# Inverse roots of the norms and chains computed on GpSimd, with its transfers planned tile by tile

## The chip, the cores and the metric

The kernel runs on one core of one Trainium2 chip. Five engines work side by side, each through its own queue in order: TensorE (PE, its weight loads shown as PEld), VectorE (DVE), ScalarE (ACT), GpSimd (POOL) and SyncE (SP, which issues DMAs). They wait for each other on semaphores. The metric is the device time of one execution in microseconds, less is better.

## What is computed

Two transformer layers over 32 sequences of 256 tokens with 128 features (8192 tokens), float32. Cut to what matters:

```python
xn = _layernorm(x)                                   # eps 1e-5
x = x + attention0(xn) + ffn0(xn)                    # attention over the 16 heads of one token; top-2 of 8 experts + a shared one
xn = _layernorm(x)
x = x + attn1(xn) + ffn1(xn)                         # ffn1: clip(xn + top-2 of 14 experts)

def attn1(x):                                        # "the chain"
    x1 = x + conv(_ln(x, ln_conv))
    h = _ln(x1, ln_attn);  q, k, v = h @ Wq.T, h @ Wk.T, h @ Wv.T
    x2 = x1 + cumsum(cumsum(q) / n * k) / n * v
    return x2 + gelu(_ln(x2, ln_boom) @ Wb.T) @ Wu.T
```

Each layer norm needs 1 / sqrt(variance + eps) for every token, and a shift, minus the mean times that root. In attn1 there are three: the first, on a tensor that is normalized already, takes a second root from the first one's ("again"); the two others are those of the chain.

## The kernel before, in words

Tokens lie 128 to a tile, 4 tiles to a chunk of 512 tokens, 16 chunks. `x_all` and `xn_all` hold all tokens in SBUF. The work falls into stages.

- **Norms.** Four batches of chunks in layer 0, five in layer 1 (`BATCHES`), written (layer, batch). DVE computes mean and variance per tile (L1301, L1304), then the inverse root of the whole batch at once, 8 to 16 columns on 128 partitions, one per tile: `inverse_root` (L1266 to L1273) makes a first guess with an integer operation and takes three Newton steps, 11 instructions, and the shift (L1308) is one more. Then ACT (L1113), or DVE for two batches (L1313), normalizes the chunks. For layer 1 DVE computes the second root, `norm_again`, from L1322 on.
- **Routing.** Five routes (`ROUTES`): two in layer 0 of 8 chunks each, three in layer 1 of 8, 5 and 3. PE computes the logits, DVE the top two experts and each token's places in a table sorted by expert (`place`, the places `pos_u` at L1389).
- **Scatter.** POOL writes the normalized tokens of a route to DRAM (`xs`) in the order of experts, by indirect DMA, two per tile (L820): 64, 64, 64, 40 and 24 of them.
- **Blocks.** SP loads 256 sorted tokens at a time (`xb<-xs`), once all of a route's scatter has landed, and the expert's weights; PE transposes them (L847, tile M), multiplies (L923, L931, L953), ACT applies the activations and copies the results out (L1157), which are stored to `ys`. There are 39, 39, 45, 33 and 25 blocks (segments 0 to 4).
- **Gather and mix.** POOL fetches the two results of each token (L833, two DMAs per tile, 8 per chunk), DVE adds them with their weights (L1489).
- **Attention of layer 0**, chunk by chunk: PE projects, DVE multiplies and reduces (L1442, L1446, L1463, L1472, 2.3 us each on 2048 columns), ACT takes the exponential, DVE adds the result to `x_all` (L1426).
- **Chains of layer 1**, for pairs of chunks, 23 steps on PE, ACT and DVE in two lanes: pairs 0, 1, 2, 3, 4, 6 in lane 0, pairs 5 and 7 in lane 1, which uses attention's memory. A lane does one pair after another. Steps 3 and 13 end in statistics on DVE (L1528, L1531), the inverse root of 8 columns and the shift (L1534); ACT waits for them to normalize (L1215, steps 4 and 14). Routes 2 and 3 use lane 0's PSUM banks: they begin when two and four pairs of that lane are done (`LANE_GAP`); route 4 begins when attention is done.

The order of every engine's instructions is fixed when the program is built. `plan()` names each stage with its engine, a cost in microseconds, a due value and the stages that it needs; `Plan.orders()` plays them through with these costs, takes on each engine the ready stage with the lowest due value, and notes the order. Attention chunk c has due values from 10 c on; the others are placed between them by `NORM_AT`, `ROUTE_AT`, `BLOCKS_AT`, `CHAIN_AT` and `MIX_AT`. On the chip an engine then runs its list strictly in this order, whatever the true times are. POOL is the exception: its list is `POOL_ORDER`, written out by hand in whole scatters and whole chunks of gathers:

```python
POOL_ORDER = ([("scatter", 0), ("scatter", 1)] + [("gather", 0, c) for c in range(0, 8)] + [("scatter", 2)]
              + [("gather", 0, c) for c in range(8, 16)] + [("scatter", 3)] + [("gather", 1, c) for c in range(0, 8)]
              + [("scatter", 4)] + [("gather", 1, c) for c in range(8, 16)])
```

In the plan a scatter costs 10.2 per chunk, a chunk's gather 10.2, and a stage on another engine that needs one starts 2.2 later (`AFTER`). A chain's step 3 costs 6.5 on DVE and step 13 8.0; a norm of n tiles costs 0.27 n + 2.7, a second root 2.9.

Of the kernel before, what the change touches and what calls it, by code (L numbers as in the profile page):

```python
# [10 lines left out]
I32 = mybir.dt.int32  # L11
# [4 lines left out]
P = 128  # L16
# [119 lines left out]

POOL_ORDER = ([("scatter", 0), ("scatter", 1)] + [("gather", 0, c) for c in range(0, 8)] + [("scatter", 2)]
# [29 lines left out]
class Plan:  # L167
# [4 lines left out]
    AFTER = {"PE": 0.25, "ACT": 0.2, "DVE": 0.15, "POOL": 2.2}  # L172
# [60 lines left out]
def plan():  # L233
# [8 lines left out]
    for layer, batch in NORMS:  # L242
# [3 lines left out]
        p.stage("DVE", "norm", ("norm", layer, batch), 0.27 * n + 2.7, at, *needs)  # L246
        for c in chunks:
            engine = normed(layer, c)[0]
            p.stage(engine, "apply" if engine == "ACT" else "norm", ("apply", layer, batch, c),
                    1.6 if engine == "ACT" else 1.1, at + 0.1, ("DVE", ("norm", layer, batch)))  # L250
        if layer:
            p.stage("DVE", "norm", ("again", layer, batch), 2.9, at + 0.6)
# [83 lines left out]
    for r, (layer, chunks, _) in enumerate(ROUTES):  # L336
        first, n = SEG_BASE[r], SEG_BLOCKS[r]
        for j in range(n + 2):
# [8 lines left out]
            if j < n:  # L347
                p.stage("PE", "blocks", ("bx", b), 0.25, at, ("POOL", ("scatter", r)), (("PE", ("bx", b - XB_RING)), 4),
# [18 lines left out]
    for i, (what, *at) in enumerate(POOL_ORDER):  # L367
        if what == "scatter":
            r = at[0]
            p.stage("POOL", "pool", ("scatter", r), 10.2 * len(ROUTES[r][1]), i, ("DVE", ("place", r)))  # L370
        else:
            n, r = MIX_ORDER.index(tuple(at)), route_of(*at)
            p.stage("POOL", "pool", ("gather", *at), 10.2, i,
                    (("ACT", ("bs", SEG_BASE[r] + SEG_BLOCKS[r] - 1)), 2.5),
                    *([("DVE", ("mix", *MIX_ORDER[n - ROWS_RING]))] if n >= ROWS_RING else []))
    for layer, c in MIX_ORDER:
        a = MIX_AT[layer]
        at = between(a[0:2], c, 8) if c < 8 else between(a[2:4], c - 8, 8)
        p.stage("DVE", "mix", ("mix", layer, c), 2.8 + 1.2 * layer, at, ("POOL", ("gather", layer, c)),
# [3 lines left out]
    for pair in range(CHUNKS // 2):  # L383
# [19 lines left out]
        for u in range(2):  # L403
            c = 2 * pair + u
            chain("ACT", 0, u, 1.3, ("DVE", ("chain", pair, 0)), ("DVE", ("again", 1, batch_of(1, 2 * pair + 1))),
# [4 lines left out]
        p.stage("DVE", "chain%d" % lane, ("chain", pair, 3), 6.5, at(3), one("PE", 2, 0), one("PE", 2, 1))  # L410
        for u in range(2):
            chain("ACT", 4, u, 1.6, ("DVE", ("chain", pair, 3)))
# [9 lines left out]
        p.stage("DVE", "chain%d" % lane, ("chain", pair, 13), 8.0, at(13), one("PE", 12, 0), one("PE", 12, 1))  # L422
        for u in range(2):
            chain("ACT", 14, u, 1.6, ("DVE", ("chain", pair, 13)))
# [31 lines left out]
def two_layers(nc, x, small, narrow, cols, wgu0, wd0, w1, w2, out):  # L456
# [8 lines left out]
    with ctx:  # L465
# [45 lines left out]
        newton = sb("newton", [P, BATCH])  # L511
        few = sb("few", [P, 10, GROUP_TILES])
# [95 lines left out]

        rstd_ready = sem("rstd_ready")
# [1027 lines left out]
```

## Time and profile before

| | |
|---|---|
| median of 3 runs | 1402.96 us (1401.47 to 1404.55) |
| the profiled execution, its own time | 1406.68 us |
| its span in the trace | 1404.9 us |
| busy: PE, DVE, ACT, POOL | 1103.5, 1099.7, 673.0, 610.1 us |
| mean granted clock of PE, share of full speed | 0.89 |

The span runs from the first instruction to the last; some 1.8 us lie around it. A busy PE is not PE at its peak, since matmuls are pipelined. Busy shares are means over stages with different limits, so the stretches have to be read one by one.

### The profile page before, as it was taken

To read this page: it belongs to the slowest core of one execution; us is meant where nothing else is said; L and a number is where in the kernel's file an instruction comes from. 1 tells how busy PE (TensorE), PEld (TensorE's weight loads), DVE (VectorE), ACT (ScalarE), POOL (GpSimd) and SP (SyncE) were. 2 spreads that over 40 slices of the span, in tenths; PEclk is the share of its full clock that TensorE was granted. 3 is DMA by queue.
4 is the path that set the end of the run, shared out by engine and by line. 5 is a ranking of instruction groups with operands and counts; after the bars stand their busy time and mean duration, and the time that the engine had idled before them with its cause. 6 is when DMAs were issued, how large, how long until landed. Compare 5 with 4: busy or idle time off the path is not lost.

```text
span 1404.9 us, 19062 instructions
## 1 busy us (share of the span) xinstructions
PE 1103.5 (79%) x5629; PEld 810.1 (58%) x5629; DVE 1099.7 (78%) x2116; ACT 673.0 (48%) x1424; POOL 610.1 (43%) x539
## 2 busy tenths in 40 slices
PE   4852689999988897777554989897578987899991
PEld 3542477776676774545431767576446666566760
DVE  6699599999889999998997789798888885553123
ACT  3350355445445644453333586766344744484550
POOL 4277788205363300000778874000787720772005
PEclk9965899999999999877686999998779998899996
DMA  9611476555474310000111645342226651153362
GB/s 327 278 46 47 121 232 188 164 173 165 146 223 134 110 50 8 1 0 0 47 44 55 173 134 148 102 122 84 68 81 190 170 157 42 63 140 106 107 184 64
DMA packets 203604, 164.85 MB, mean 117 GB/s; under 512 B 36430, under 2 KB 182222, under 8 KB 203374
## 3 DMA queue, kind: packets, MB, share of 16 engines
q1 hardware_dynamic: 137118, 104.33, 25.3%
q0 software_dynamic: 16384, 33.59, 8.1%
q10 hardware_dynamic: 50000, 25.73, 6.2%
q8 instruction: 46, 0.75, 0.2%
q14 instruction: 56, 0.46, 0.1%
HBM read 104.54 MB, written 59.01 MB: 116 GB/s over the span
## 4 chain that ended last, share of the span: by engine, by line
PE 46%; POOL 16%; DVE 10%; issue 8%; DMA 8%; ACT 7%; SPq 4%; POOLq 0%; ACTq 0%; DVEq 0%
POOL xs L820 14%; PE M L953 9%; PE M L923 7%; DMA xb<-xs 7%; PE M L931 3%; PE M L847 3%; PE A L982 2%; PE C L1080 2%; PE C L888 2%; PE C L847 2%; PE C L1059 2%; POOL rows L833 2%; PE A L1012 1%; DVE att_work L1446 1%; ACT xn_all L1113 1%
## 5 line engine op out<-in xcount | busy, mean ns | idle before, releaser
L820 POOL DMA_INDIRECT xs<-xn_all,pos_u x256 | 304.8, 1191 | 487.4 <-DVE pos_u L1389 410.6
L833 POOL DMA_INDIRECT rows<-ys,pos_u x256 | 290.3, 1134 | 284.4 <-DMA ys<-yb 161.3
L953 PE MATMUL M<-w_ring,act_b 128*128 128x128 f32 x1448 | 210.2, 290 | 8.6 <-ACT xbT L1139 8.6
L923 PE MATMUL M<-xbT,w_ring 128*128 128x256 f32 x724 | 197.5, 397 | 12.3 <-ACT xbT L1139 12.2
L953 PEld LDWEIGHTS M<-w_ring,act_b 128*128 128x128 f32 x1448 | 184.1, 196 | 38.1 <-issue 24.4
L923 PEld LDWEIGHTS M<-xbT,w_ring 128*128 128x128 f32 x724 | 133.4, 200 | 43.8 <-issue 16.3
L1442 DVE TENSOR_TENSOR att_work<-att_work 128x2048 f32<-128x2048 f32 x64 | 144.8, 2286 | 0.1
L1463 DVE TENSOR_TENSOR att_work<-att_work 128x2048 f32<-128x2048 f32 x64 | 144.9, 2283 | 0.0
L1446 DVE TENSOR_REDUCE att_work<-att_work 128x256 f32<-128x2048 f32 x64 | 144.1, 2277 | 0.0
L1472 DVE TENSOR_REDUCE att_work<-att_work 128x128 f32<-128x2048 f32 x64 | 142.6, 2250 | 0.0
L1157 ACT COPY yb<-M 128x256 f32<-128x256 f32 x181 | 67.3, 372 | 151.6 <-PE M L953 150.8
L847 PE MATMUL M<-sm,xb 128*128 128x128 f32 x362 | 76.4, 294 | 73.9 <-DMA xb<-xs 73.3
L1148 ACT ACTIVATE act_b<-M,b_ring 128x256 f32<-128x256 f32 x206 | 86.3, 470 | 66.1 <-PE M L923 66.0
L847 PEld LDWEIGHTS M<-sm,xb 128*128 128x128 f32 x362 | 46.2, 147 | 119.6 <-DMA xb<-xs 105.5
L847 PE MATMUL C<-sm,chain_work 128*128 128x128 f32 x192 | 37.5, 336 | 75.0 <-ACT chain_work L1215 39.1
L1139 ACT COPY xbT<-M 128x256 f32<-128x256 f32 x181 | 67.2, 371 | 59.6 <-PE M L847 58.9
L931 PE MATMUL M<-xbT,w_ring 128*128 128x256 f32 x312 | 82.9, 389 | 5.1 <-DVE act_b L1417 5.0
L847 PEld LDWEIGHTS C<-sm,chain_work 128*128 128x128 f32 x192 | 27.5, 172 | 83.3 <-ACT chain_work L1215 43.1
L1489 DVE SCALAR_TENSOR_TENSOR xn_all<-rows,w_pair,xn_all 128x128 f32<-128x128 f32 x128 | 36.5, 347 | 39.3 <-DMA rows<-ys,pos_u 38.7
L1417 DVE TENSOR_TENSOR act_b<-act_b,M 128x512 f32<-128x512 f32 x78 | 53.2, 682 | 16.8 <-PE M L931 15.5
L1144 ACT ACTIVATE act_b<-M 128x512 f32<-128x512 f32 x78 | 46.6, 597 | 37.7 <-PE M L923 37.0
L982 PE MATMUL A<-wqkv,att_work 128*128 128x384 f32 x128 | 59.1, 547 | 5.4 <-DVE att_work L1432 3.9
(259 smaller groups left out, 1995.4 us busy)
## 6 DMA issues: line engine op xcount, KB each, us to landing
w_ring<-w SPq DMA_DIRECT2D x206, 128.0 KB
xb<-xs SPq DMA_DIRECT2D x181, 128.0 KB
ys<-yb ACTq DMA_DIRECT2D x181, 128.0 KB
w_ring<-wgu SPq DMA_DIRECT2D x78, 256.0 KB
xs<-rows SPq DMA_DIRECT2D x20, 640.0 KB, 9.7
w_ring<-wd SPq DMA_DIRECT2D x78, 128.0 KB
x_all<-x SPq DMA_DIRECT2D x8, 512.0 KB, 12.0
xs<-xn_all,pos_u POOLq DMA_INDIRECT x256, 2.2
```

Of the source, the lines that this page charges most:

```text
L820: pool.indirect_dma_start(xs[group], bass.IndirectOffsetOnAxis(ap=pos_u[:, s, t:t + 1], axis=0), xn_all[:, t, :], None).then_inc(scattered ...
L833: pool.indirect_dma_start(rows[:, n % ROWS_RING, t, s, :], None, ys[r], bass.IndirectOffsetOnAxis(ap=pos_u[:, s, at:at + 1], axis=0))\
L847: last = nc.tensor.transpose(bank[:, t * P:(t + 1) * P], tile, ident)
L923: last = nc.tensor.matmul(M1[:, f * BT:(f + 1) * BT], w_ring[:, slot, f * P:(f + 1) * P], xbT[:, b % 2, :], start=True, stop=True)
L931: last = nc.tensor.matmul(M2[:, f * BT:(f + 1) * BT], w_ring[:, slot, F + f * P:F + (f + 1) * P], xbT[:, b % 2, :], start=True, stop=True)
L953: last = nc.tensor.matmul(bank[:, t * D:(t + 1) * D], act_b[:, b % 2, f, t * P:(t + 1) * P], w_ring[:, slot, 2 * F + f * D:2 * F + (f + 1) ...
L982: nc.tensor.matmul(bank[:, 0:QKV], xT[:, t * P:(t + 1) * P], wqkv[:, :], start=True, stop=False)
L1148: last = nc.scalar.activation(act_b[:, b % 2, f, :], M1[:, f * BT:(f + 1) * BT], ACT.Gelu, bias=b1_ring[:, b % W_RING, f:f + 1])
L1442: made[t % 2] = L.mark(v.tensor_tensor(prod[t % 2], q, k, ALU.mult))
L1446: summed[t % 2] = L.mark(v.reduce_sum(score[:, t, :, :], prod[t % 2], axis=AX.X))
L1463: made[t % 2] = L.mark(v.tensor_tensor(prod_v[t % 2], p, w, ALU.mult))
L1472: summed[t % 2] = L.mark(v.reduce_sum(att[:, t, :].rearrange("p (h d) -> p h d", d=DH), prod_v[t % 2], axis=AX.X))
```

## The change

The roots and shifts of six of the nine norms (all but those in `DVE_ROOTS`), all five second roots, and both roots of all eight chains move from DVE to POOL. The new code takes four instructions for a Newton step on POOL where DVE takes three: 14 instructions for an inverse root, 2 for a shift. Each is linked: it waits for the one in front. DVE raises a semaphore after the statistics (`stats_ready`, `x2_stats`), POOL waits for it, computes, and raises the one that ACT waits for as before. POOL gets buffers of its own for the steps. POOL's list now comes from the plan: scatters and gathers are stages of one tile (two DMAs, 2.9 each) in the old order among themselves, and the roots (3.0 each, due before everything) go between them wherever the plan finds the statistics ready.

```diff
+DVE_ROOTS = ((0, 0), (0, 1), (1, 4))
...
-    AFTER = {"PE": 0.25, "ACT": 0.2, "DVE": 0.15, "POOL": 2.2}
+    AFTER = {"PE": 0.25, "ACT": 0.2, "DVE": 0.15, "POOL": 0.2}
...
-        p.stage("DVE", "norm", ("norm", layer, batch), 0.27 * n + 2.7, at, *needs)
+        own = (layer, batch) in DVE_ROOTS
+        p.stage("DVE", "norm", ("norm", layer, batch), 0.27 * n + (2.7 if own else 0.4), at, *needs)
+        if not own:
+            p.stage("POOL", "roots", ("root", layer, batch), 3.0, -99, ("DVE", ("norm", layer, batch)))
+        rooted = ("DVE", ("norm", layer, batch)) if own else ("POOL", ("root", layer, batch))
...
-            p.stage("DVE", "norm", ("again", layer, batch), 2.9, at + 0.6)
+            p.stage("POOL", "roots", ("again", layer, batch), 3.0, -98, rooted)
...
-                p.stage("PE", "blocks", ("bx", b), 0.25, at, ("POOL", ("scatter", r)), (("PE", ("bx", b - XB_RING)), 4),
+                p.stage("PE", "blocks", ("bx", b), 0.25, at, (("POOL", ("scatter", r, chunks[-1] * TILES + TILES - 1)), 4.0), (("PE", ("bx", b - XB_RING)), 4),
...
-            p.stage("POOL", "pool", ("scatter", r), 10.2 * len(ROUTES[r][1]), i, ("DVE", ("place", r)))
+            for c in ROUTES[r][1]:
+                for t in range(TILES):
+                    p.stage("POOL", "pool", ("scatter", r, c * TILES + t), 2.9, i, ("DVE", ("place", r)))
...
-            p.stage("POOL", "pool", ("gather", *at), 10.2, i,
-                    (("ACT", ("bs", SEG_BASE[r] + SEG_BLOCKS[r] - 1)), 2.5),
-                    *([("DVE", ("mix", *MIX_ORDER[n - ROWS_RING]))] if n >= ROWS_RING else []))
+            for t in range(TILES):
+                p.stage("POOL", "pool", ("gather", *at, t), 2.9, i,
+                        (("ACT", ("bs", SEG_BASE[r] + SEG_BLOCKS[r] - 1)), 2.5),
+                        *([("DVE", ("mix", *MIX_ORDER[n - ROWS_RING]))] if n >= ROWS_RING else []))
...
-        p.stage("DVE", "mix", ("mix", layer, c), 2.8 + 1.2 * layer, at, ("POOL", ("gather", layer, c)),
+        p.stage("DVE", "mix", ("mix", layer, c), 2.8 + 1.2 * layer, at, (("POOL", ("gather", layer, c, TILES - 1)), 2.0),
...
-        p.stage("DVE", "chain%d" % lane, ("chain", pair, 3), 6.5, at(3), one("PE", 2, 0), one("PE", 2, 1))
+        p.stage("DVE", "chain%d" % lane, ("chain", pair, 3), 3.9, at(3), one("PE", 2, 0), one("PE", 2, 1))
+        p.stage("POOL", "chain%d" % lane, ("chain", pair, 3), 3.0, -99, ("DVE", ("chain", pair, 3)))
...
-        p.stage("DVE", "chain%d" % lane, ("chain", pair, 13), 8.0, at(13), one("PE", 12, 0), one("PE", 12, 1))
+        p.stage("DVE", "chain%d" % lane, ("chain", pair, 13), 5.4, at(13), one("PE", 12, 0), one("PE", 12, 1))
+        p.stage("POOL", "chain%d" % lane, ("chain", pair, 13), 3.0, -99, ("DVE", ("chain", pair, 13)))
...
+            def inverse_root(y, var, n):
+                g = nc.gpsimd
+                v_eps, step = pool_eps[:, 0:n], pool_newton[:, 0:n]
+                L.link(g.tensor_scalar(v_eps, var, EPS, None, ALU.add))
+                L.link(g.tensor_scalar(y.bitcast(I32), v_eps.bitcast(I32), -0.5, ROOT_GUESS, ALU.mult, ALU.add))
+                for _ in range(ROOT_STEPS):
+                    L.link(g.tensor_tensor(step, y, y, ALU.mult))
+                    L.link(g.tensor_tensor(step, step, v_eps, ALU.mult))
+                    L.link(g.tensor_scalar(step, step, -0.5, 1.5, ALU.mult, ALU.add))
+                    L.link(g.tensor_tensor(y, y, step, ALU.mult))
+            def shift_of(shift, mean, rstd):
+                L.link(nc.gpsimd.tensor_tensor(shift, mean, rstd, ALU.mult))
+                return nc.gpsimd.tensor_scalar(shift, shift, -1.0, None, ALU.mult)
...
+            def chain(pair, k):
+                lane, turn = lane_turn(pair)
+                m = chain_memory[lane]
+                pool.wait_ge(x2_stats[lane], turn * 2 + (1 if k == 3 else 2))
+                inverse_root(m.rstd[:, :], m.mv[:, :, 1], 2 * TILES)
+                shift_of(m.shift[:, :], m.mv[:, :, 0], m.rstd[:, :]).then_inc(x2_normed[lane], 1)
...
-            for what, *at in POOL_ORDER:
+            for what, *at in ORDER["POOL"]:
...
-                    L.link(last)
-                    inverse_root(m.rstd[:, :], m.mv[:, :, 1], 2 * TILES)
-                    v.scalar_tensor_tensor(m.shift[:, :], m.mv[:, :, 0], -1.0, m.rstd[:, :], ALU.mult, ALU.mult)\
-                        .then_inc(x2_normed[lane], 1)
+                    last.then_inc(x2_stats[lane], 1)
```

## Rows read from the trace of the kernel before

**Rows 1.** The page's busy times: us, share of span, instructions.
```profile
PE 1103.5 (79%) x5629; PEld 810.1 (58%) x5629; DVE 1099.7 (78%) x2116; ACT 673.0 (48%) x1424; POOL 610.1 (43%) x539
```

**Rows 2.** Windows: stretch, length, busy us (PE, PEld, DVE, ACT, POOL), clock, DMA.
```profile
60.00:1146.00 1086.00, 860.69 (x4426) 636.42 (x4427) 960.54 (x1552) 528.71 (x1093) 508.99 (x424) 0.88 0.38 108
1044.00:1363.00 319.00, 284.67 (x1508) 206.17 (x1509) 174.16 (x527) 174.26 (x409) 134.06 (x126) 0.95 0.46 129
1146.00:1405.00 259.00, 205.93 (x1063) 146.07 (x1061) 106.39 (x422) 122.74 (x286) 86.18 (x88) 0.90 0.36 103
```

**Rows 3.** Timeline (start, us, operation): last attention add, last block copy.
```profile
1146.40 0.69 DVE L1426 TENSOR_TENSOR x_all<-x_all,AY 128x512 f32<-128x512 f32 x1 [6.20 <-PE AY L989]
...
1363.05 0.37 ACT L1157 COPY yb<-M 128x256 f32<-128x256 f32 x1 [0.61 <-PE M L953]
```

**Rows 4.** Timeline, PE: first block behind scatters 0, 2, 3; idle in brackets.
```profile
157.99 0.69 PE L847 MATMUL M<-sm,xb 128*128 128x128 f32 x2 [13.78 <-DMA xb<-xs]
...
771.12 0.69 PE L847 MATMUL M<-sm,xb 128*128 128x128 f32 x2 [17.72 <-DMA xb<-xs]
...
1043.17 0.69 PE L847 MATMUL M<-sm,xb 128*128 128x128 f32 x2 [5.95 <-DMA xb<-xs]
```

**Rows 5.** Timeline, DVE: the first work after its two long dry spells.
```profile
164.55 0.69 DVE L1432 TENSOR_TENSOR att_work<-att_work,A 128x512 f32<-128x512 f32 x1 [15.28 <-PE A L1020]
...
779.14 1.14 DVE L1489 SCALAR_TENSOR_TENSOR x_all<-rows,w_pair,x_all 128x128 f32<-128x128 f32 x4 [16.47 <-DMA rows<-ys,pos_u]
```

**Rows 6.** Timeline, DVE: three roots' first rows and the rows behind.
```profile
76.42 0.17 DVE L1268 TENSOR_SCALAR var_eps<-mv_all 128x16 f32<-128x16 f32 x1
...
78.81 0.68 DVE L1432 TENSOR_TENSOR att_work<-att_work,A 128x512 f32<-128x512 f32 x1
...
449.16 0.17 DVE L1322 TENSOR_TENSOR again_all<-rstd_all 128x16 f32<-128x16 f32 x1
...
451.95 0.69 DVE L1417 TENSOR_TENSOR act_b<-act_b,M 128x512 f32<-128x512 f32 x1
...
478.43 0.17 DVE L1268 TENSOR_SCALAR var_eps<-ch_mv 128x8 f32<-128x8 f32 x1
...
480.73 0.68 DVE L1417 TENSOR_TENSOR act_b<-act_b,M 128x512 f32<-128x512 f32 x1
```

**Rows 7.** Timeline, POOL and DVE: POOL's set-up arithmetic, one DVE row beside.
```profile
24.52 2.16 POOL L795 TENSOR_TENSOR chain_work<-chain_work 1x1024 f32<-1x1024 f32 x1
24.73 1.99 DVE L1273 SCALAR_TENSOR_TENSOR rstd_all<-newton,rstd_all 128x16 f32<-128x16 f32 x1
26.75 1.03 POOL L796 CAST bias_parts<-chain_work 1x1024 bf16<-1x1024 f32 x1
...
29.08 0.45 POOL L800 TENSOR_TENSOR rows<-rows 14x128 f32<-14x128 f32 x1
```

**Rows 8.** Timeline, POOL and DVE in scatter 0: transfers beside a DVE product.
```profile
82.45 0.96 POOL L820 DMA_INDIRECT xs<-xn_all,pos_u  x1 [0.30 <-issue]
83.10 2.28 DVE L1442 TENSOR_TENSOR att_work<-att_work 128x2048 f32<-128x2048 f32 x1
83.72 2.49 POOL L820 DMA_INDIRECT xs<-xn_all,pos_u  x1 [0.30 <-issue]
```

**Rows 9.** The page's groups (busy us, mean ns): DVE's two large products.
```profile
L1442 DVE TENSOR_TENSOR att_work<-att_work 128x2048 f32<-128x2048 f32 x64 | 144.8, 2286 | 0.1
L1463 DVE TENSOR_TENSOR att_work<-att_work 128x2048 f32<-128x2048 f32 x64 | 144.9, 2283 | 0.0
```

**Rows 10.** Groups on POOL in the windows of scatters 0, 2 and 3.
```profile
L820 POOL DMA_INDIRECT xs<-xn_all,pos_u x64 | 75.1, 1173 | 49.5 <-DVE pos_u L1389 30.3 <-issue 19.2
...
L820 POOL DMA_INDIRECT xs<-xn_all,pos_u x64 | 77.8, 1216 | 219.6 <-DVE pos_u L1389 200.4 <-issue 19.2
...
L820 POOL DMA_INDIRECT xs<-xn_all,pos_u x40 | 46.8, 1169 | 131.4 <-DVE pos_u L1389 119.5 <-issue 11.9
```

**Rows 11.** Waits: engine and line, releaser, us in total, times, longest us.
```profile
ACT chain_work L1215 <- DVE ch_shift L1534: 50.1, 7, 13.5
```

More of the change, by code:

```diff
@@ L249, in plan @@
             p.stage(engine, "apply" if engine == "ACT" else "norm", ("apply", layer, batch, c),
-                    1.6 if engine == "ACT" else 1.1, at + 0.1, ("DVE", ("norm", layer, batch)))
+                    1.6 if engine == "ACT" else 1.1, at + 0.1, rooted)
         if layer:
-            p.stage("DVE", "norm", ("again", layer, batch), 2.9, at + 0.6)
+            p.stage("POOL", "roots", ("again", layer, batch), 3.0, -98, rooted)
         for r, (of, chunks_r, _) in enumerate(ROUTES):
@@ L404, in plan @@
             c = 2 * pair + u
-            chain("ACT", 0, u, 1.3, ("DVE", ("chain", pair, 0)), ("DVE", ("again", 1, batch_of(1, 2 * pair + 1))),
+            chain("ACT", 0, u, 1.3, ("DVE", ("chain", pair, 0)), ("POOL", ("again", 1, batch_of(1, 2 * pair + 1))),
                   normed(1, c))
@@ L684, in bias @@
             return bias_parts[:, at:at + n]
+        POOL_ROOTS = [key for key in NORMS if key not in DVE_ROOTS]
         def norm_index(layer, batch):
@@ L837, in _ @@
-            for what, *at in POOL_ORDER:
-                if what == "scatter":
-                    scatter(*at)
-                else:
-                    gather(*at)
+            def inverse_root(y, var, n):
[8 more added lines that the diff above has]
+                    L.link(g.tensor_tensor(y, y, step, ALU.mult))
@@ new lines, in chain, with scatter @@
+            def chain(pair, k):
[4 more added lines that the diff above has]
+                shift_of(m.shift[:, :], m.mv[:, :, 0], m.rstd[:, :]).then_inc(x2_normed[lane], 1)
+            def scatter(r, t):
+                if t == group_tiles(r).start:
+                    pool.wait_ge(placed, r + 1)
+                    if len(clears(r)):
+                        pool.wait_ge(zeros_sent[r], 16 * len(clears(r)))
+                for s in range(2):
+                    pool.indirect_dma_start(xs[ROUTES[r][2]], bass.IndirectOffsetOnAxis(ap=pos_u[:, s, t:t + 1], axis=0),
+                                            xn_all[:, t, :], None).then_inc(scattered[r], 16)
@@ new lines, in gather @@
+            def gather(layer, c, t):
+                n, r = MIX_ORDER.index((layer, c)), route_of(layer, c)
+                if t == 0:
+                    if c == ROUTES[r][1][0]:
+                        for slot in range(YB_RING):
+                            pool.wait_ge(ys_sent[slot], 16 * times(slot, YB_RING, SEG_BASE[r] + SEG_BLOCKS[r]))
+                    if n >= ROWS_RING:
+                        pool.wait_ge(mixed, n - ROWS_RING + 1)
+                for s in range(2):
+                    at = c * TILES + t
+                    pool.indirect_dma_start(rows[:, n % ROWS_RING, t, s, :], None, ys[r],
+                                            bass.IndirectOffsetOnAxis(ap=pos_u[:, s, at:at + 1], axis=0))\
+                        .then_inc(gathered[n % ROWS_RING], 16)
@@ L843, in _ @@
+            stages = {"root": root, "again": norm_again, "chain": chain, "scatter": scatter, "gather": gather}
+            for what, *at in ORDER["POOL"]:
+                stages[what](*at)
         @block.tensor
@@ L1304, in norm @@
                     last = v.bn_aggr(mv_all[:, t, :], stats[:, i, :])
+                if (layer, batch) not in DVE_ROOTS:
+                    last.then_inc(stats_ready, 1)
+                    return
                 L.link(last)
```

56 lines of the change are left out of this document (23 added, 33 removed).

## The prediction

> **What bounds the kernel now.** I read the page's busy shares first [rows 1]: PE and DVE are busy 79% and 78% of the span, POOL 43%, so no engine fills it and the limit has to be looked for stage by stage. The windows view [rows 2] splits it. From the first attention work to the last attention chunk's add, at 1146.4 [rows 3], DVE is busy 960.5 of 1086 us, 88%: this stretch is DVE's. After it DVE is busy only 106.4 of 259 us. There the blocks on PE carry the end: from 1044 to 1363 us, up to the last block's copy [rows 3], PE is busy 284.7 of 319 us, and gathers and mixes follow as a fixed tail of 42 us.
>
> The rest of the DVE stretch is lost in a few places. PE stands at the head of its queue, waiting for the first xb load behind a scatter: 13.8, 17.7 and 5.9 us [rows 4]. DVE runs dry behind the first two, for 15.3 and 16.5 us [rows 5]. So the reader should see two things: DVE work before 1146 us is worth nearly its length, and a scatter that ends later than the planner thought holds PE, and through PE everything.
>
> **What the change takes off DVE.** A chain root (12 instructions) runs from 478.43 until the next work starts at 480.73, 2.3 us; the root of a 16-column norm from 76.42 to 78.81, 2.4 us; the second root of a layer-1 norm from 449.16 to 451.95, 2.8 us [rows 6]. Before 1146 us there are 10 chain roots (chains 0 to 4), 6 norm roots and 4 second roots: 23.0 + 14.4 + 11.2 = 48.6 us. DVE is busy 88% there, so I count 88% of it: **-43 us**. After 1146 us another 6 chain roots and one second root leave, 16.6 us, worth nothing, since PE covers them; without that cover the six would lie on lane 1's path.
>
> **What a root costs on POOL.** No row shows POOL computing on 8 or 16 columns. Its linked arithmetic in the set-up [rows 7] takes 0.45 us on 128 columns and 2.16 us on 1024 with two inputs, 1.9 ns a column over some 0.2 us; one-input casts are shorter, 1.03 us on 1024; the next linked one starts 0.07 us after the end. That makes some 0.28 us for an operation on 8 to 16 columns and, for 16 of them (14 for the inverse root, 2 for the shift), an estimate of 4.5 us. The ends: DVE's own pace, 16 x 0.19 = 3.0 us [rows 6], and the 128-column operation unshortened, 16 x 0.52 = 8.3 us. I take 4.5: 8 columns are nearest to the fixed part.
>
> DVE makes it longer. While a DVE product with two SBUF inputs ran 2.28 us from 83.10, the POOL transfer begun at 83.72 took 2.49 us instead of the usual 0.96 and ended 0.83 us after the product [rows 8]. The two kinds of product hold DVE 144.8 + 144.9 us [rows 9], 27% of the 1086, so a root there takes 4.5 / 0.73 = **6.2 us**, with ends of 3.0 and 11.4. The planner charges 3.0. In return POOL holds DVE: a 0.17 us operation took 1.99 us at 24.73 beside POOL's two-input one [rows 7]. The 20 roots and second roots before 1146 us last 124 us, in which DVE starts some 15 products (27% of 124, over 2.28) and perhaps as many smaller two-input operations, each held at most 0.28 us: 0 to 8 us, I take **+4 us**.
>
> The Trainium skill, GPSIMD Engine Reference, "When to use GPSIMD", speaks against the change: elementwise work belongs on VectorE, GpSimd being about twice as slow with two inputs. Twice DVE's 0.19 us for all 16 would be 6.1 us, 8.3 beside the products, an estimate that adds 2.1 us to each root and some 19 us to the sum below. The set-up rows speak for the smaller value, because on so few columns the fixed part is most of it.
>
> **What the tile-wise plan gives back.** The planner charged a scatter 10.2 us a chunk. The rows [rows 10] give, busy and issue time together, 94.3 us for scatter 0, 97.0 for scatter 2 and 58.7 for scatter 3: 11.8, 12.1 and 11.7 a chunk. So the plan held them 12.7, 15.4 and 7.7 us too short, close to PE's holds [rows 4]. The new charge is 2.9 a tile, 11.6 a chunk, and the first block waits 4.0 us behind the scatter instead of 2.2: 13.0, 13.0 and 8.8 us of error out. But roots now sit among the transfers: two norm roots in scatter 0 (the first one's statistics end at 76.4 [rows 6]), two of chain 2, which starts as scatter 2 does, one of chain 4 in scatter 3. Each is 3.2 us longer than charged: 6.4, 6.4 and 3.2 us of error in. Net 6.6, 6.6 and 5.6 us less hold: **-18 us** (-32 if roots cost what the plan says, 0 at 11.4 us). The scatters themselves end 12, 12 and 6 us later. I count that at nothing, because until 1146 us DVE and not the blocks sets the pace; without that cover it is those 6 to 12 us.
>
> **What the new waits cost.** A chain root is awaited by ACT's normalization at L1215, a norm's by the one at L1113; behind them in ACT's queue stand block copies, qkv copies and the softmax exp, on which PE and DVE wait. Sixteen such waits before 1146 us end 3.2 us later than planned, 51 us of ACT. ACT waits for chain roots already, 50.1 us in seven places and up to 13.5 [rows 11], while DVE's two long dry spells lie behind scatters [rows 5]: queues ahead of DVE absorb most. I take a quarter, **+13 us**; the ends are 0 and 51.
>
> **The tail.** One root of chain 5, which starts as route 4 is placed, falls among scatter 4's transfers, +4.5 us before its blocks. The six roots of chains 5 to 7, 4.5 us against 3.0 planned, hold the order on PE 1.5 us each, a quarter of it felt: together **+7 us**. The second roots keep no one: a chain's start comes later by due time.
>
> Sum: -43 + 4 - 18 + 13 + 7 = -37 us. From the profiled execution's own 1406.7 us that gives 1369.7; that execution lies 3.7 us above the median of the runs, 1403.0, so I forecast **1366 us**. The ends of the unknown costs reach from -43 - 32 + 7 = -68 to -43 + 8 + 0 + 51 + 7 = +23.
>
> **Rivals.** *The chain lane takes over: slower.* Routes 2 and 3 start only when chains 1 and 3 are through, the chains of a lane follow each other, and each has two roots. If a root with the pair of transfers that it finds running (2 x 0.96 us and the issue between [rows 8, 10], 2.5) costs 2.5 + 11.4 us instead of 2.3, eight roots put 93 us into lane 0 ahead of route 3. Against that stand DVE's relief up to there (44 us of the 48.6, at 88% 39), the hold of 17.7 us that chain 2 sits out too, and some 12 us from an earlier start, 69 in all: +24 us, 1427. It decides from 69 / 8 = 8.6 us more a root. Rows 8 speak for it; against it, chains 0 and 1 meet an idle POOL, which stood still 200.4 us before scatter 2 [rows 10]. Chance 0.10, with milder forms near 1410.
> *The lateness eats the relief.* Half of ACT's 51 us and the whole 8 us of POOL's hold on DVE reach the end and the scatter holds stay: -43 + 26 + 8 + 7 = -2, 1401. Chance 0.06.
> *POOL blocks itself.* Its order is fixed by planned times; where DVE's statistics come later than planned, a root waits and holds the transfers behind it. Five us at each of five roots among transfers cost 25 us: 1391. Chance 0.14.
> *Relief in full, holds gone:* -49 - 32 + 4 + 7 = -70, some 1335 to 1345. PE has room for it, 34 of 319 us [rows 2]. Chance 0.14.
>
> **The numbers.** The forecast has the other 0.56, with 1350 to 1385 as its own range. The range 1336 to 1405 leaves out most of the slower rival and the very best outcomes. A difference under 0.2% (2.8 us) is about what a measurement of this kernel cannot tell from none. Faster by more: 0.56 + 0.14 + 0.14 = 0.84; within: 0.04 and slower: 0.12, the second rival shared between them.
>
> **What would show it.** In the changed profile: L1268 to L1273 on DVE in three norms alone, DVE's busy time down by some 65 us; POOL's arithmetic at 0.2 to 0.35 us an operation, a few drawn out past 2 us beside DVE's products; PE's holds behind scatters 0 and 2 under 12 us; the last add before 1115 us. Wrong: roots over 9 us, ACT waiting far over 50 us at L1215 with DVE gaps to match, or scatter 3 no earlier than 981 us.

## The result, and the profile after

| | before | after |
|---|---|---|
| median (lowest to highest) | 1404.14 us (1401.47 to 1404.55, 5 runs) | 1412.43 us (1410.53 to 1416.84, 5 runs) |
| profiled execution: its span | 1404.9 us | 1408.3 us |
| mean granted clock of PE | 0.890 | 0.889 |

After to before is 1.0063, 95% interval 1.0042 to 1.0084: the change makes the kernel 0.6% slower. The forecast of 1366 us and its range up to 1405 us were wrong, and so was the sign.

The page's busy times, which answer to [rows 1], and its chain that ended last, by engine:

```profile
PE 1092.4 (78%) x5629; PEld 800.3 (57%) x5629; DVE 1043.0 (74%) x1782; ACT 678.7 (48%) x1429; POOL 741.6 (53%) x976
...
PE 37%; POOL 22%; DVE 13%; issue 9%; ACT 7%; DMA 7%; SPq 4%; POOLq 0%; ACTq 0%; DVEq 0%
```

The work did move. DVE lost 334 instructions and 56.7 us, POOL took 131.5 us. PE is busy 78% as before, and the execution is no shorter, so what DVE gave up became idle time. The windows over the stretches of [rows 2]:

```profile
60.00:1146.00 1086.00, 843.59 (x4363) 621.79 (x4364) 925.04 (x1349) 529.49 (x1085) 606.47 (x753) 0.87 0.37 105
1044.00:1363.00 319.00, 271.16 (x1456) 195.39 (x1455) 139.64 (x416) 170.71 (x404) 170.33 (x264) 0.95 0.47 132
1146.00:1405.00 259.00, 212.73 (x1125) 151.24 (x1123) 83.42 (x290) 127.72 (x300) 119.11 (x196) 0.94 0.42 116
```

Up to 1146 us DVE was busy 925.0 us in place of 960.5, and PE did less too, 843.6 in place of 860.7 us. The timeline (start, length, operation, idle time before it in brackets), with the places that answer to [rows 3] (last add, last block copy), [rows 4] (PE's first block behind scatters 0, 2 and 3) and [rows 5] (DVE dry):

```profile
77.00 0.27 POOL L832 TENSOR_SCALAR pool_eps<-mv_all 128x16 f32<-128x16 f32 x1
...
78.63 2.28 DVE L1490 TENSOR_TENSOR att_work<-att_work 128x2048 f32<-128x2048 f32 x1
78.86 2.13 POOL L838 TENSOR_TENSOR rstd_all<-rstd_all,pool_newton 128x16 f32<-128x16 f32 x1
...
83.75 0.26 POOL L843 TENSOR_SCALAR shift_all<-shift_all 128x16 f32<-128x16 f32 x1
...
84.05 6.27 ACT L1168 ACTIVATE xn_all<-x_all,shift_all,rstd_all 128x128 f32<-128x128 f32 x16 [11.41 <-POOL shift_all L843]
...
98.18 6.26 ACT L1168 ACTIVATE xn_all<-x_all,shift_all,rstd_all 128x128 f32<-128x128 f32 x16 [0.63 <-POOL shift_all L843]
...
112.98 1.15 ACT L1225 ACTIVATE att_work<-att_work 128x512 f32<-128x512 f32 x2
113.65 0.69 DVE L1507 TENSOR_REDUCE att_work<-att_work 128x32 f32<-128x512 f32 x1 [20.39 <-ACT att_work L1225]
...
168.30 0.69 PE L902 MATMUL M<-sm,xb 128*128 128x128 f32 x2 [2.19 <-DMA xb<-xs]
...
791.71 0.38 PE L902 MATMUL M<-sm,xb 128*128 128x128 f32 x2
...
1007.99 0.24 POOL L832 TENSOR_SCALAR pool_eps<-ch_mv 128x8 f32<-128x8 f32 x1 [9.85 <-DVE ch_mv L1579]
...
1009.91 2.15 POOL L838 TENSOR_TENSOR ch_rstd<-ch_rstd,pool_newton 128x8 f32<-128x8 f32 x1
1012.13 2.13 POOL L835 TENSOR_TENSOR pool_newton<-ch_rstd 128x8 f32<-128x8 f32 x1
...
1058.91 0.69 PE L902 MATMUL M<-sm,xb 128*128 128x128 f32 x2 [14.84 <-DMA xb<-xs]
...
1123.52 0.69 DVE L1474 TENSOR_TENSOR x_all<-x_all,AY 128x512 f32<-128x512 f32 x1 [3.56 <-PE AY L1044]
...
1366.79 0.37 ACT L1212 COPY yb<-M 128x256 f32<-128x256 f32 x1 [0.61 <-PE M L1008]
```

Two places show how a late root stops other engines. **The first root.** It takes from 77.00 to 84.01, 7.0 us where 3.0 were planned, one of its operations standing 2.13 us beside a DVE product. ACT waits 11.4 us for it. In ACT's fixed list two normalizations and their copies stand before the exponential of the first attention chunk (L1225), and DVE, which needs that exponential, stands still for 20.4 us. **Scatter 3.** POOL holds its transfers 9.85 us until chain 4's statistics arrive, then computes 8.85 us with two operations drawn out. PE meets the first block 14.8 us too early, where it was 5.9 [rows 4]. Behind scatters 0 and 2 PE's holds are down to 2.2 us and nothing, and yet the first blocks there start 10 and 21 us later than before. The last add comes 23 us earlier than before, but the blocks do not, and they carry the end. How much of the loss each of these stops makes is not to be read from them; the ends of the stages, further down, tell more.

The waits view (engine and line, releaser, us in total, times, longest us), to [rows 11]; the last line is from the same view of ACT alone:

```profile
ACT chain_work L1270 <- POOL ch_shift L843: 65.1, 11, 22.0
...
DVE att_work L1507 <- ACT att_work L1225: 37.9, 5, 20.4
DVE x_all L1474 <- PE AY L1044: 36.5, 9, 11.1
...
ACT xn_all L1168 <- POOL shift_all L843: 21.9, 6, 11.4
```

ACT waits 65.1 + 21.9 = 87.0 us for POOL's roots, and DVE 37.9 + 36.5 = 74.4 us at these two places. The lines of the kernel before that stand beside [rows 11]:

```profile
ACT att_work L1215 <- DVE ch_shift L1534: 12.1, 1, 12.1
ACT xn_all L1113 <- DVE shift_all L1308: 5.3, 2, 4.4
...
DVE x_all L1426 <- PE AY L989: 22.3, 7, 6.3
DVE att_work L1459 <- ACT att_work L1170: 11.2, 2, 9.3
```

So ACT waited 50.1 + 12.1 + 5.3 = 67.5 us for roots before, and DVE 33.5 us at the same two places. ACT's wait for the chains' shifts is hardly longer (65.3 with 0.2 at a third place, against 62.2), the one for the norms' is, and DVE's idle time there more than doubled. POOL's groups between place 2 and the end of scatter 2 (busy, mean ns, idle before), to [rows 10]:

```profile
L877 POOL DMA_INDIRECT xs<-xn_all,pos_u x64 | 76.7, 1198 | 84.8 <-DVE pos_u L1437 65.8 <-issue 18.9
L838 POOL TENSOR_TENSOR ch_rstd<-ch_rstd,pool_newton 128x8 f32<-128x8 f32 x6 | 5.2, 862 | 0.5
L835 POOL TENSOR_TENSOR pool_newton<-ch_rstd 128x8 f32<-128x8 f32 x6 | 5.1, 842 | 0.5
...
L836 POOL TENSOR_TENSOR pool_newton<-pool_newton,pool_eps 128x8 f32<-128x8 f32 x6 | 1.2, 201 | 0.5
```

An undisturbed operation takes 0.20 us (L836). Those that meet DVE products bring the mean of L835 and L838 to 0.85 us, and chain 2's two roots last 17.5 us together. A root undisturbed in the tail takes 4.50 us. All 27 last 166.5 us, where the plan had 27 x 3.0 = 81. (Here and below a second root is counted without its two leading multiplications; with them it is 172.1 us.)

### The profile page after: what moved, and what is told of

Read it like the earlier page. It is cut to its first block, busy times and chain, and to the rows that moved or that the text cites. A ratio compares the mean times of both kernels' runs of the same rounds, so it can differ in the third digit from the quotient of the medians.

```text
span 1408.3 us, 19169 instructions
## 1 busy us (share of the span) xinstructions
PE 1092.4 (78%) x5629; PEld 800.3 (57%) x5629; DVE 1043.0 (74%) x1782; ACT 678.7 (48%) x1429; POOL 741.6 (53%) x976
## 4 chain that ended last, share of the span: by engine, by line
PE 37%; POOL 22%; DVE 13%; issue 9%; ACT 7%; DMA 7%; SPq 4%; POOLq 0%; ACTq 0%; DVEq 0%
POOL xs L877 8%; DMA xb<-xs 7%; PE M L1008 7%; POOL rows L890 6%; PE M L978 4%; PE C L1130 2%; PE M L986 2%; PE C L902 2%; PE M L902 2%; PE C L1135 2%; PE C L943 2%; PE A L1037 2%; POOL pool_newton L835 2%; DVE att_work L1520 2%; PE C L1114 2%
## 5 line engine op out<-in xcount | busy, mean ns | idle before, releaser
L877 POOL DMA_INDIRECT xs<-xn_all,pos_u x256 | 308.0, 1203 | 209.6 <-DVE pos_u L1437 133.8
L890 POOL DMA_INDIRECT rows<-ys,pos_u x256 | 280.3, 1095 | 173.3 <-issue 140.7
L1008 PE MATMUL M<-w_ring,act_b 128*128 128x128 f32 x1448 | 207.3, 287 | 11.3 <-ACT xbT L1194 10.8
L1520 DVE TENSOR_REDUCE att_work<-att_work 128x128 f32<-128x2048 f32 x64 | 142.5, 2250 | 0.0
L902 PEld LDWEIGHTS M<-sm,xb 128*128 128x128 f32 x362 | 46.4, 146 | 96.4 <-DMA xb<-xs 80.6
L832 POOL TENSOR_SCALAR pool_eps<-ch_mv 128x8 f32<-128x8 f32 x16 | 4.0, 248 | 164.4 <-DVE ch_mv L1579 164.0
L1194 ACT COPY xbT<-M 128x256 f32<-128x256 f32 x181 | 67.3, 372 | 43.9 <-PE M L902 42.9
L1537 DVE SCALAR_TENSOR_TENSOR xn_all<-rows,w_pair,xn_all 128x128 f32<-128x128 f32 x128 | 36.5, 346 | 58.3 <-DMA rows<-ys,pos_u 57.8
L1270 ACT ACTIVATE chain_work<-chain_work,ch_shift,ch_rstd 128x128 f32<-128x128 f32 x96 | 38.6, 483 | 65.5 <-POOL ch_shift L843 65.1
```

The costliest lines, as they stand in the source:

```text
L877: pool.indirect_dma_start(xs[ROUTES[r][2]], bass.IndirectOffsetOnAxis(ap=pos_u[:, s, t:t + 1], axis=0), xn_all[:, t, :], None).then_inc(sc ...
L890: pool.indirect_dma_start(rows[:, n % ROWS_RING, t, s, :], None, ys[r], bass.IndirectOffsetOnAxis(ap=pos_u[:, s, at:at + 1], axis=0))\
L902: last = nc.tensor.transpose(bank[:, t * P:(t + 1) * P], tile, ident)
L1008: last = nc.tensor.matmul(bank[:, t * D:(t + 1) * D], act_b[:, b % 2, f, t * P:(t + 1) * P], w_ring[:, slot, 2 * F + f * D:2 * F + (f + 1) ...
L1194: nc.scalar.copy(xbT[:, b % 2, :], M0[:, 0:BT]).then_inc(xbT_ready, 1)
L1520: summed[t % 2] = L.mark(v.reduce_sum(att[:, t, :].rearrange("p (h d) -> p h d", d=DH), prod_v[t % 2], axis=AX.X))
```

## The experiments

Two readings. **The plan's error:** the engines' lists are made for roots of 3.0 us and kept strictly, so each late root stops an engine whose next instructions were ready, and the stop passes through the cross-linked lists. **The length:** a longer root in the chains' paths and among transfers costs, wherever it is planned. A third came up on the way: that the planner's list is a matter of luck.

**The plan alone.** All roots on DVE, the tile-wise POOL plan kept:

```diff
-DVE_ROOTS = ((0, 0), (0, 1), (1, 4))
+DVE_ROOTS = tuple((layer, b) for layer in range(2) for b in range(len(BATCHES[layer])))
```

(and the chains' and second roots' DVE stages as before).

> All roots back on DVE; POOL's list still comes from the plan, tile by tile, with the new charges for transfers. Theory A (the loss comes from roots that last longer on POOL than planned, and the fixed lists hand that lateness on to every engine): the holds of PE behind scatters 0, 2 and 3 (13.8, 17.7, 5.9 us before) mostly vanish and nothing takes their place, 1380 to 1392 us. Rival B (the end is set by PE and the chains behind the attention, whatever DVE and POOL save before): 1400 to 1406 us. Rival C (the tile-wise list itself is the harm): slower than before, 1408 us or more.

Measured: 1382.05 us, ratio 0.9833 (0.9796 to 0.9869). The plan alone gains 21 us. The forecast's 18 us had the late roots taken off already; for roots that cost what the plan says, as here, it had 32, and two thirds of that came. PE's holds behind the scatters, to [rows 4]; behind scatter 3 there is none, though PE stands 15.5 us for DVE shortly before:

```profile
160.32 0.69 PE L907 MATMUL M<-sm,xb 128*128 128x128 f32 x2 [6.81 <-DMA xb<-xs]
...
762.62 0.69 PE L907 MATMUL M<-sm,xb 128*128 128x128 f32 x2 [5.90 <-DMA xb<-xs]
...
1028.24 1.11 PE L907 MATMUL A<-sm,att_work 128*128 128x128 f32 x4 [15.52 <-DVE att_work L1540]
...
1034.46 0.38 PE L907 MATMUL M<-sm,xb 128*128 128x128 f32 x2
```

So the roots on POOL cost 30 us net.

**Shorter and longer roots in the same lists.** One, then five, Newton steps on POOL in place of three; nothing else changes, and roots of one step are less exact:

```diff
-                for _ in range(ROOT_STEPS):
+                for _ in range(1):
```

> One Newton step instead of three in POOL's roots (the result is less exact, nothing else is left out): 8 instructions instead of 16, some 2.3 us alone and 3.4 beside DVE's products, about the 3.0 us that the plan charges. The order on every engine is the changed kernel's. Theory A: some 3.3 us less lateness at 20 roots before the last attention chunk ends, most of it felt: 1360 to 1385 us. Rival B (PE and the tail set the end): 1400 to 1410 us. Rival D (a root on POOL costs by its hand-over and its place between transfers, not by its length): 1400 us or more.

> Five Newton steps instead of three in POOL's roots: 24 instructions instead of 16, about 2.4 us more alone and 3.5 more beside DVE's products. The order on every engine is unchanged. Theory A, lateness handed on nearly whole: 20 roots times 3.5 us, and some of the seven behind, 1450 to 1485 us. If three quarters of it were absorbed, as the prediction took it: 1425 to 1435 us. Rivals B and D: under 1420 us.

Measured: 1353.05 us, ratio 0.9628 (0.9605 to 0.9652), and 1474.21 us, ratio 1.0503 (1.0479 to 1.0528). The roots last 83.6 and 243.4 us in all, against 166.5: -83 us give -59, +77 give +62. Each us of root is worth 0.7 to 0.8 us of time; the short ones gained more than expected. ACT's wait of 65.1 us for the chains' shifts is 96.4 us with five steps, and DVE's for the exponentials 53.6:

```profile
ACT chain_work L1270 <- POOL ch_shift L843: 96.4, 11, 24.3
...
DVE att_work L1507 <- ACT att_work L1225: 53.6, 6, 25.4
```

**DVE's relief by itself.** The kernel before, in its own order, with the Newton steps left out of DVE's roots (so these are rough):

```diff
-                for _ in range(ROOT_STEPS):
+                for _ in range(0):
```

> The kernel before with no Newton step in DVE's roots (the roots are rough guesses, nothing else is left out): 3 instructions instead of 12 in 27 roots, 1.8 us off each, in the old order and with the old plan. What DVE's relief alone is worth. The prediction's step (88% of it before 1146 us): 20 roots times 1.8 us, times 0.88, 32 us faster, about 1372 us. Rival B (worth nothing at the end): 1398 us or more. Between these, the share that the fixed order lets through.

Measured: 1391.8 us, ratio 0.9911 (0.989 to 0.9932). The page's busy times:

```profile
PE 1100.5 (79%) x5629; PEld 809.2 (58%) x5629; DVE 1055.8 (76%) x1846; ACT 672.9 (48%) x1424; POOL 608.1 (44%) x539
```

DVE has 43.9 us less to do than in [rows 1]. 22 of its 30 roots (the expectation counted 27) lie ahead of the last add, which makes some 32 us there, and the time falls by 12. In an order made for longer roots, DVE's relief is worth a little over a third of its length, not 88%.

**Whose roots.** The chains' roots back on DVE (one of the places is shown), then the norms' and second roots instead:

```diff
-        p.stage("POOL", "chain%d" % lane, ("chain", pair, 3), 3.0, -99, ("DVE", ("chain", pair, 3)))
+        if (pair, 3) in POOL_CHAIN:
+            p.stage("POOL", "chain%d" % lane, ("chain", pair, 3), 3.0, -99, ("DVE", ("chain", pair, 3)))
```

> The changed kernel with the chain's 16 roots back on DVE; norms and agains keep theirs on GpSimd (11 roots, some 64 of the 166 us of root time). If the chain's roots carry the loss (ACT's and PE's waits for the shifts, the roots inside scatters 2 and 3, the roots of the tail), this gives 1375 to 1392 us. If the norms' roots do (DVE dry for the exponentials behind the late apply, from the first block on), it stays at 1400 to 1414 us. If the loss goes by root time alone, whoever owns it, about 1412 - 0.63 x 30 = 1393 us.

> The other half: the changed kernel with norms' roots and agains back on DVE and only the chain's 16 roots on GpSimd (some 103 of the 166 us of root time). If the chain's roots carry the loss: 1398 to 1415 us. If the norms' do: 1378 to 1390 us. By root time alone: 1382 + 0.62 x 30 = 1401 us.

Measured: norms only 1391.23 us, ratio 0.9894 (0.9819 to 0.997); chains only 1410.67 us, ratio 1.0037 (1.0003 to 1.0071). Against the plan alone the norms cost 9 us and the chains 29. The second is 10 us over what root time alone would give, so the chains carry most of the loss. The split is rough: each of the two kernels has an order of its own, and further down two orders differ by 21 us with the same roots.

**The same instructions, planned at what they last.** Only the costs given to the planner change (a second root's like the first line, step 13's like the second):

```diff
-            p.stage("POOL", "roots", ("root", layer, batch), 3.0, -99, ("DVE", ("norm", layer, batch)))
+            p.stage("POOL", "roots", ("root", layer, batch), 5.9, -99, ("DVE", ("norm", layer, batch)))
...
-        p.stage("POOL", "chain%d" % lane, ("chain", pair, 3), 3.0, -99, ("DVE", ("chain", pair, 3)))
+        p.stage("POOL", "chain%d" % lane, ("chain", pair, 3), (7.5 if pair < 5 else 4.7), -99, ("DVE", ("chain", pair, 3)))
```

> The changed kernel, with GpSimd's stages planned at what its roots lasted: 5.9 us for a norm's root or again, 7.5 us for a root of chains 0 to 4 and 4.7 us for one of chains 5 to 7, in place of 3.0 us each; every instruction is the same, only the fixed order differs. Two readings of the loss are left. If the loss is the error of the plan (engines put in an order that the late roots break), the order made for the true length gives most of it back: at most 1390 us, near the 1382 us of the kernel that has the plan alone. If the length itself costs, because each chain step and each transfer must wait for it wherever it is put, the order helps little: 1402 to 1420 us.

Measured: **1354.93 us, ratio 0.9634 (0.9553 to 0.9715)**, 57 us under the changed kernel. Its 27 roots last 167.0 us in all, as long as before (166.5). The length is not the main cause. The timeline of ACT at the first root shows what another list does:

```profile
79.58 0.63 ACT L1225 ACTIVATE att_work<-att_work 128x512 f32<-128x512 f32 x1 [4.80 <-DVE att_work L1500]
84.89 6.27 ACT L1168 ACTIVATE xn_all<-x_all,shift_all,rstd_all 128x128 f32<-128x128 f32 x16 [4.68 <-POOL shift_all L843]
...
100.78 6.26 ACT L1168 ACTIVATE xn_all<-x_all,shift_all,rstd_all 128x128 f32<-128x128 f32 x16 [2.40 <-POOL shift_all L843]
106.95 0.61 ACT L1225 ACTIVATE att_work<-att_work 128x512 f32<-128x512 f32 x1
```

The first half's exponential now stands ahead of the normalization that waits for the root, the second half's right behind the next. The normalization itself starts no earlier (84.89 against 84.05). DVE's dry spell of 20.4 us is gone: chunk 0's add ends at 142.6 us, in the changed kernel at 154.1, before at 140.5. The waits of the same kernel (the answers for ACT and DVE):

```profile
ACT chain_work L1270 <- POOL ch_shift L843: 31.9, 6, 22.3
ACT xn_all L1168 <- POOL shift_all L843: 7.5, 3, 4.7
...
DVE att_work L1507 <- ACT att_work L1225: 8.1, 3, 4.1
DVE x_all L1474 <- PE AY L1044: 7.6, 3, 3.4
```

ACT waits 39.4 us for the roots in place of 87.0, and DVE 15.7 us for these two in place of 74.4. PE's holds behind scatters 0 and 2, in contrast, are longer than in the changed kernel:

```profile
174.46 0.69 PE L902 MATMUL M<-sm,xb 128*128 128x128 f32 x2 [19.49 <-DMA xb<-xs]
...
773.03 0.69 PE L902 MATMUL M<-sm,xb 128*128 128x128 f32 x2 [12.11 <-DMA xb<-xs]
```

Of the 57 us of span, PE's idle time makes 33 and its busy time 24 (1068.2 in place of 1092.4 us, at a mean granted clock of 0.902 in place of 0.889). Whether PE's shorter rows only follow from its fewer stops no run separates.

Ends of stages, us from the start of the span (a chain's, with its last addition; a block's, with its copy out):

| | before | after | plan alone | planned as measured |
|---|---|---|---|---|
| add of chunk 0 | 140.5 | 154.1 | 142.5 | 142.6 |
| add of chunk 6 | 512.3 | 497.4 | 499.8 | 492.6 |
| chain 1 | 626.2 | 634.0 | 614.7 | 616.3 |
| scatter 2 | 767.3 | 786.9 | 758.8 | 769.6 |
| place 3 | 980.9 | 975.1 | 963.3 | 947.7 |
| scatter 3 | 1039.8 | 1055.5 | 1025.2 | 1021.8 |
| first block of segment 3 | 1053.2 | 1078.0 | 1042.0 | 1033.8 |
| last add | 1147.1 | 1124.2 | 1128.7 | 1056.6 |
| last block | 1363.4 | 1367.2 | 1344.3 | 1308.3 |

Against the plan alone, the changed kernel is 12 us behind at the first chunk, but that is made up: the add of chunk 6 comes 2 us earlier. (Against the kernel planned as measured, which has the same relief, 12 us have shrunk to 5 there.) So the stop at the first root, the most striking in the timeline, is not what lasts. Chain 1 ends 19 us behind, and scatter 2, which waits for that chain, starts 12 us later (672.7 against 660.8) and takes 114.2 us in place of 98.0, with chain 2's two roots among its transfers. Its end is 28 us behind, scatter 3's 30. From there to the last block copy the changed kernel takes no longer (312 against 319 us), so against the plan alone the loss is made ahead of the tail, in the chains and in scatter 2. Against the kernel planned as measured, which is through scatter 3 34 us earlier, the other 25 us are lost behind it (312 against 287 us).

**Two steps, planned as such.** Two Newton steps (less exact), planned at 4.5, 5.7 and 3.6 us.

> The changed kernel with two Newton steps in GpSimd's roots in place of three (12 operations in place of 16; the roots are less exact) and its stages planned at 4.5, 5.7 and 3.6 us. By the dose seen in the kernels with one, three and five steps (0.63 to 0.82 us of time for each us of root), a total of some 125 us in place of 166 gives 1380 to 1390 us; with a plan that fits as well, if the plan's error costs, 1365 to 1380 us.

Measured: 1370.83 us, ratio 0.9755 (0.9685 to 0.9824). Within the range, yet slower than three steps planned as measured. That left luck open, and more root lengths were put into the lists. The first four:

> The order of the kernel planned as measured (5.9, 7.5 and 4.7 us), with one Newton step in GpSimd's roots (8 operations, less exact, some 84 us in all in place of 167), so that each root ends some 3 us before its plan. If only a root later than its plan costs, ending early gives little: 1335 to 1356 us. If the length costs in any order, as 0.63 us for each us in the order made for 3.0 us: 1355 - 0.63 x 83 = 1303 us.

> The changed kernel's instructions (three Newton steps) in an order planned for roots that last as long as those of five steps: 9.1, 10.2 and 7.0 us. If only lateness costs: 1350 to 1385 us, well under 1412. If the plan for 5.9 to 7.5 us met a lucky order, and the planned length has no bearing: anywhere from 1350 to 1420, as likely near 1412 as near 1355.

> Five Newton steps in GpSimd's roots (24 operations, some 243 us in all), in the order planned for just that (9.1, 10.2 and 7.0 us). In the order planned for 3.0 us they gave 1474 us. If the error of the plan is the loss: 1360 to 1395 us, though the roots are half as long again as the changed kernel's. If the length costs wherever it is put: 1355 + 0.63 x 76 = 1403 us at least, up to 1470.

> The changed kernel's instructions planned halfway between its own 3.0 us and what was measured: 4.4, 5.2 and 3.8 us. If lateness costs in proportion: halfway between 1412 and 1355, 1375 to 1395 us. If the order is a matter of luck: any value from 1345 to 1420.

And four that change the roots and keep a list, or change the list and keep the roots:

> The order planned halfway (4.4, 5.2 and 3.8 us), with one Newton step (8 operations, less exact), so that no root is late in it. With three steps it gave 1372.5 us. If its distance from 1355 us is lateness: 1335 to 1350 us. If it is a poorer order whatever the roots do: 1362 to 1373 us.

> The order planned as measured (5.9, 7.5 and 4.7 us), with two Newton steps (12 operations, less exact, some 121 us in all). Both ways of reading put it between the 1340 us of one step and the 1355 us of three: 1343 to 1352 us. It is to stand beside the 1371 us that the same roots gave in the order planned for them; what lies between the two is order alone.

> Three Newton steps in the order planned for two (4.5, 5.7 and 3.6 us), each root some 1.5 us later than planned, 45 us in all. If lateness costs 0.7 us for each us: 1371 + 0.7 x 45 = 1402 us, 1390 to 1412. If that order is poor in itself and has slack at the roots: 1371 to 1382 us.

> Two Newton steps in the changed kernel's own order (planned for 3.0 us), some 40 us of lateness in place of 85. One step gave 1353, three 1412, five 1474 us. If lateness costs in proportion: 1380 to 1388 us. If it only costs past some slack: 1353 to 1370 us.

All medians (us); a row is one order of all engines' lists, a column one length of root, total in brackets. Each differs from the kernels above in the same two places, the steps and the planned costs. The kernels were run in four groups, with the kernel before beside each, whose median lies between 1403.6 and 1409.2 us; so a few us between two entries tell nothing.

| planned at (norms, chains 0 to 4, chains 5 to 7) | 1 step (83 to 84) | 2 steps (109 to 124) | 3 steps (161 to 167) | 5 steps (243 to 255) |
|---|---|---|---|---|
| 3.0, 3.0, 3.0 (the changed kernel's) | 1353.1 | 1375.8 | 1412.4 | 1474.2 |
| 4.4, 5.2, 3.8 | 1340.6 | | 1372.5 | |
| 4.5, 5.7, 3.6 | | 1370.8 | 1387.4 | |
| 5.9, 7.5, 4.7 (as measured) | 1340.2 | 1349.6 | 1354.9 | |
| 9.1, 10.2, 7.0 | | | 1361.9 | 1393.9 |

- Along the first row each us of root costs 0.56, 0.87 and 0.80 us: 22.7 us for 40.7, 36.6 for 42.2, 61.8 for 76.9. The second step costs less than the later ones, so there is some slack, and the 1375.8 us lies between the two expectations.
- In the order planned as measured, three steps cost 14.7 us more than one for 84 us of root: 0.18. The 1303 us of the length reading did not come.
- Down the column of three steps the time falls from 1412 to 1355 as the plan nears the truth. Planned too long it is 1362, which can't be told from 1355: the ratios, 0.9684 (0.9621 to 0.9747) and 0.9634 (0.9553 to 0.9715), overlap. Both orders between lie between, though not in line: the costs of 4.4, 5.2 and 3.8 us give 1372.5, under the 1375 to 1395 expected, the nearly equal 4.5, 5.7 and 3.6 us give 1387.4.
- Five steps planned as five give 1393.9 us, 80 under the 1474.2 of the first row. In that order 88 us more of root still cost 32, so length is not free.
- In the second order the loss goes with the lateness: 1340.6 with no root late, 1372.5 with three steps. In the third, lateness cost 16.6 us for 40 us of root, 0.4, less than the 0.7 expected; 1387.4 us lies between the two ranges of that run.
- Luck is real but smaller. Of two-step roots, the order planned for just these gave 1370.8, the order for three steps 1349.6: 21 us by order alone. The 15 us between the two nearly equal plans are of that kind too. Which stage makes that order poor stays open.

The best kernels are one step in the order as measured, 1340.24 us, ratio 0.9532 (0.947 to 0.9593), and with the three steps of the change 1354.93 us.

## Why the prediction was wrong

The runs split the change into three parts, which add up to what was measured (differences of medians; the kernel before, run beside the changed one, had 1404.14, so +8.3):

| part | forecast | measured |
|---|---|---|
| tile-wise plan alone, no root on POOL (1403.58 to 1382.05) | -32 | -21.5 |
| DVE's relief, POOL's hold on DVE, the tail, with the roots planned truly (1382.05 to 1354.93) | -43 + 4 + 7 = -32 | -27.1 |
| the roots' lateness (1354.93 to 1412.43) | +14 at the scatters, +13 at ACT's waits = +27 | **+57.5** |
| sum | -37 | +8.9 |

The forecast's -18 for the scatters is split here into its own two terms, -32 if roots cost what the plan says and +14 because they do not. Each measured part compares two different orders, so by the table above some 15 to 20 us of it can be luck of the order.

**What the new waits cost: the step that failed.** I counted sixteen waits of 3.2 us, 51 us, and took a quarter, since ACT's queues would absorb the rest; with 14 us at the scatters, the lateness was priced at 27. It is larger, 166.5 - 81 = 85 us over all 27 roots, and two thirds of it reach the end: 57.5 us, twice the price. Within the 57.5 us the table gives 59.3 us for three steps in place of one in the changed kernel's order, less 14.7 for the same in the better one, 44.6 by lateness; the other 12.9 us are what the order itself loses with short roots (1353.1 against 1340.2), some of it lateness too, since one-step roots of chains 0 to 4 last 3.7 us on average where 3.0 were planned. I looked for the price in ACT's waits, and that was the wrong place: ACT waits 87.0 us for roots in place of 67.5, not 51 more, while chain 1 ends 19 us and scatter 2 28 us behind the plan alone. That ACT waits for chain roots already [rows 11] without DVE running dry did not show that late roots are absorbed. A likely reason, not shown by a run, is that the old waits were in the plan and an unplanned one has the next engine's work queued behind it. How much of the 57.5 us passes through the chain lane, the scatters and ACT's list each stays open.

**The planner's 3.0 us stood in the diff.** I put 6.2 us beside it and used the difference for the scatters (-18 in place of -32) and for that quarter. The roots' price was right: 4.50 us undisturbed (4.5 forecast), 6.7 us on average in the first twenty (6.2; 6.9 with the leading multiplications of second roots). The doubling that the Trainium skill, GPSIMD Engine Reference, "When to use GPSIMD", gives is for operations with two inputs; I had put it on all 16, 6.1 us. Ten of the 16 have two inputs, and with the others at DVE's 0.19 us, about the line rate that the page has for one input, the estimate by it is 4.9. The trace has 0.20 us for either kind (L836, L837) and some 0.08 to the next, against DVE's 0.19 [rows 6]: half as long again.

**The 88% for DVE's relief** can't be told from the rest of the second line, whose -27.1 us is under the 43 us of relief alone. In the old list some 32 us of relief gave 12, so relief without a new list is worth far less than the prediction took it for.

**The tile-wise plan** is right in kind, and two thirds of its -32 us came. Alone it brings the holds of 13.8, 17.7 and 5.9 us [rows 4] to 6.8, 5.9 and 0. But a hold's length is a poor measure of time: the changed kernel has 2.2, 0 and 14.8 us and starts the blocks later, the kernel planned as measured has 19.5 and 12.1 us behind scatters 0 and 2 and is 57 us faster.

**POOL's hold on DVE** was forecast at 0 to 8 us, and next to none came. The instructions that DVE lost were busy 57 us in the kernel before, and those that both kernels have in equal number take 0.4 us more in all. DVE's busy time fell by 56.7 us and not by the 65 named as a sign because the 65 us hold the steps between linked instructions too.

**The rivals.** "The lateness eats the relief" is nearest to what happened, and it had a chance of 0.06. It let 26 us at ACT and all 32 us of the plan's gain be lost, 58 us, which meets the 57.5 in size; the paths are not shown to be those two. Its 1401 us misses the 1412 because the plan alone gave 21.5 and not 32. "POOL blocks itself" is seen in scatter 3, which stands 9.85 us for chain 4's statistics: 80.1 us from start to end against 61.7 with the plan alone. "The chain lane takes over" needed 8.6 us more a root. The eight roots of chains 0 to 3 last 58 us, and POOL starts them 15 us in all after their statistics; less 8 x 2.3 us on DVE that is 6.8 more a root. So the lane does not take over in full, and chain 3 ends 7 us earlier than before (14 later than with the plan alone); but with only the chains' roots on POOL the time is 1410.7 us, and the milder form "near 1410" that the prediction names is not excluded. Of the signs named, the last add before 1115 us failed (1124.2). DVE's gaps came; ACT's wait at its chain line is 65.1 us in place of 50.1, more but not far more. POOL's drawn-out operations and PE's holds behind scatters 0 and 2 came as forecast and did not make the kernel faster.

## What to carry to other kernels

Where every engine runs a fixed list made from planned costs, a stage that lasts twice its planned cost is not a small error on an idle engine: here each us of it beyond the plan cost 0.4 to 0.9 us of time, while a us that was planned for cost 0.2 to 0.4. Before moving work to a slower engine, put its measured cost, disturbance by the other engines included, into the plan; rather too long (9.1 for 5.9 us cost nothing clear of the spread) than too short (3.0 for 5.9 cost 57). And compare orders with the same instructions before judging the move itself: order alone was worth 15 to 21 us here. The stop that stands out most in a timeline need not be the one that lasts.

## What was not expected of the hardware

That a short operation ends only with the product beside it, and that the drawn-out operations often come in pairs. POOL's 128x8 operation takes 0.20 us. Of the roots' operations, 21 last 2.1 to 2.35 us; each of them runs beside a DVE product of 128x2048 with two inputs (2.28 us) and ends 0.06 to 0.10 us after it. Beside DVE's reductions of the same size, with one input, none of the 108 that start there takes over 0.26 us. Where two products follow each other, the next operation is caught too (2.15 and 2.13 us at 1009.9 and 1012.1), and the root takes 8.85 us; 14 of the 21 stand in such pairs. The estimate by shares gave 6.2 for all alike; measured were 4.6 to 9.0 us from the first instruction to the last in the first twenty, so no single planned cost fits them all.
